# Key strengths broadcast by TensorE into PSUM, and inverse decays stored without their pair products

## The edit

In the first stage TensorE multiplies a broadcast column of the identity with `beta`, which puts one head's strengths on all 128 partitions of a PSUM bank; VectorE, between its second and third tap of the next head, multiplies the keys with them from there. The trip of the strengths through DRAM, their row tiles and the 16 GpSimd products are gone. GpSimd keeps the products for the pair partners. The pair products of the inverse decays go to tiles of their own in the first stage and are no longer stored, so that `ia` is half as large in SBUF and in DRAM (4 MB instead of 8 MB over the four groups), and two of four clearing memsets are gone. In the second stage ScalarE copies 16 of 32 columns of each group of `cols`, and GpSimd forms the pair products there, one product of 32 elements for each of 128 leaves; TensorE's transposes wait for them as well.

```diff
@@ -73,17 +73,17 @@
     nba = sb("nba", [P, H])
     wb, bb = sb("wb", [P, KT, H]), sb("bb", [H, 2])
     beta, valid = sb("beta", [H, S]), sb("valid", [H, S])
-    strength = [sb(f"strength{i}", [P, S]) for i in two]
     nones = sb("nones", [P, P])
     y = [sb(f"y{i}", [P, S]) for i in range(3)]
     ex = [sb(f"ex{i}", [P, S]) for i in range(HG)]
     pr = [sb(f"pr{i}", [P, S // 2]) for i in two]
+    j01, j23 = sb("j01", [P, STEPS, HG]), sb("j23", [P, STEPS, HG])
     j3, j4 = sb("j3", [P, STEPS, HG]), sb("j4", [P, STEPS, HG])
     kk, vr, ia, ke = ([], [], [], [])
     for i in two:
         kk.append(sb(f"kk{i}", [P, STEPS, LEAF, HG]))
         vr.append(sb(f"vr{i}", [P, STEPS, LEAF, HG]))
-        ia.append(sb(f"ia{i}", [P, STEPS, 2, LEAF, HG]))
+        ia.append(sb(f"ia{i}", [P, STEPS, LEAF, HG]))
         ke.append(sb(f"ke{i}", [P, STEPS, 2, LEAF, HG]))
     ac, ac_rows = sb("ac", [P, CHUNKS, H]), sb("ac_rows", [P, 2, P])
     al, dd, cio, qq, ident = (keep[n] for n in ("al", "dd", "cio", "qq", "ident"))
...
@@ -129,11 +129,6 @@
         load(0)
         load(1)
         hooks["masks"](sp)
-        sp.wait_ge(sig["beta"], 1)
-        sp.dma_start(scratch["beta"], beta[:, :]).then_inc(sig["beta_out"], 16)
-        sp.wait_ge(sig["beta_out"], 16)
-        for h in two:
-            sp.dma_start(strength[h][:, :], scratch["beta"][h:h + 1, :].broadcast_to([P, S])).then_inc(sig["strength"][h], 16)

         for hg in range(GROUPS):
             last = HG * hg + HG - 1
@@ -148,7 +143,7 @@
             if hg + 1 == GROUPS:
                 sp.wait_ge(sig["projected"], unit(Q, last) + 1)
                 hooks["other_groups"](sp)
-            sp.wait_ge(sig["pair"], 3 * hg + 2)
+            sp.wait_ge(sig["ia"], HG * hg + HG)
             out("ia", ia)
             if hg + 2 < GROUPS:
                 sp.wait_ge(sig["projected"], unit(Q, last) + 1)
@@ -173,6 +168,14 @@
                 pe.wait_ge(sig["ke"], h)
             pe.wait_ge(sig["ones"], 1)
             nc.tensor.matmul(ps[:, GB, 0:S // 2], nones[:, :], pr[h % 2][:, :], start=True, stop=True).then_inc(sig["g_mm"], 1)
+
+        def strength_rows(h):
+
+            if h == 0:
+                pe.wait_ge(sig["beta"], 1)
+            else:
+                pe.wait_ge(sig["kt"], h)
+            nc.tensor.matmul(ps[:, XB, :], ident[0:H, h:h + 1].broadcast_to([H, P]), beta[:, :], start=True, stop=True).then_inc(sig["strength_mm"], 1)

         def freed(u):

@@ -194,11 +197,14 @@
                     mm = nc.tensor.matmul(ps[:, u % BANKS, 0:n], w[hg % 2][:, what, k, hh, :], xT[:, k, lo:S],
                                           start=(k == 0), stop=(k == KT - 1))
                 mm.then_inc(sig["projected"], 1)
+                if what == Q:
+                    strength_rows(h)
                 if what == Q and h >= 2:
                     key_products(h - 2)
         key_products(H - 2)
         key_products(H - 1)

+        pe.wait_ge(sig["kt"], H)
         for _ in range(24):
             nc.tensor.matmul(ps[:, XB, 0:P], ident[:, :], ident[:, :], start=True, stop=True)

@@ -238,9 +244,6 @@
                 if h >= 1:
                     silu(what, h - 1)
                 last_tap(what, h)
-            if h >= 1 and h + 1 < H:
-                act.wait_ge(sig["kt"], h)
-                act.dma_start(strength[(h + 1) % 2][:, :], scratch["beta"][h + 1:h + 2, :].broadcast_to([P, S])).then_inc(sig["strength"][(h + 1) % 2], 16)
             if h % HG == 0:
                 for n in range(h, h + HG):
                     act.wait_ge(sig["projected"], unit(A, n) + 1)
@@ -274,6 +277,18 @@
             else:
                 ins.then_inc(sig["conv"], 1)

+        def decayed_keys(h):
+            hg, hh = divmod(h, HG)
+            par = hg % 2
+            dve.wait_ge(sig["silu"], 3 * h + 1)
+            dve.wait_ge(sig["strength_mm"], h + 1)
+            if hh == 0:
+                dve.wait_ge(sig["zeroed"], 2)
+                if 64 * (hg // 2 - 1) + 64 > 0:
+                    dve.wait_ge(sig["stored"][par], 64 * (hg // 2 - 1) + 64)
+            nc.vector.tensor_tensor(ke[par][:, :, 0, :, hh], kk[par][:, :, :, hh],
+                                         ps[:, XB, :].rearrange("p (m t) -> p m t", t=LEAF), ALU.mult).then_inc(sig["kt"], 1)
+
         def partner_keys(h):
             hg, hh = divmod(h, HG)
             par = hg % 2
@@ -287,14 +302,13 @@
             par = hg % 2
             dve.wait_ge(sig["a_exp"], h + 1)
             if j == 0:
-                dve.wait_ge(sig["zeroed"], 4)
                 if 64 * (hg // 2 - 1) + 64 > 0:
                     dve.wait_ge(sig["stored"][par], 64 * (hg // 2 - 1) + 64)
                 if 3 * (hg - 2) + 3 > 0:
                     dve.wait_ge(sig["vr"], 3 * (hg - 2) + 3)
                 if hg - 1 > 0:
                     dve.wait_ge(sig["cio"], hg - 1)
-            nc.vector.tensor_scalar(ia[par][:, :, 0, :, j], ex[h % HG][:, :].rearrange("p (m t) -> p m t", t=LEAF),
+            nc.vector.tensor_scalar(ia[par][:, :, :, j], ex[h % HG][:, :].rearrange("p (m t) -> p m t", t=LEAF),
                                          1.0, IA_MAX, ALU.add, ALU.min).then_inc(sig["ia"], 1)

         def leaf_decays(hg):
@@ -306,6 +320,8 @@
             dve.wait_ge(sig["y"], 3 * h + 2)
             tap(K, h, 2)
             tap(V, h, 2)
+            if h >= 1:
+                decayed_keys(h - 1)
             dve.wait_ge(sig["tap"], 6 * h + 1)
             tap(K, h, 1)
             dve.wait_ge(sig["tap"], 6 * h + 2)
@@ -328,25 +344,18 @@
                 inverse_decays(HG * hg + 2 * hh + 1)
             if hh == 3 and hg + 1 < GROUPS:
                 leaf_decays(hg)
+        decayed_keys(H - 1)
         partner_keys(H - 2)
         partner_keys(H - 1)
         leaf_decays(GROUPS - 1)

     def gpsimd(pool):
-        for tile in (ia[0], ke[0], ia[1], ke[1]):
+        for tile in (ke[0], ke[1]):
             nc.gpsimd.memset(tile[:, :, :, :, :], 0.0).then_inc(sig["zeroed"], 1)
         mul = lambda o, a, b: nc.gpsimd.tensor_tensor(o, a, b, ALU.mult)
-        def decayed_keys(h):
+        def pair_products(h):
             hg, hh = divmod(h, HG)
             par = hg % 2
-            pool.wait_ge(sig["silu"], 3 * h + 1)
-            pool.wait_ge(sig["strength"][h % 2], 16 * (h // 2) + 16)
-            if hh == 0:
-                pool.wait_ge(sig["zeroed"], 4)
-                if 64 * (hg // 2 - 1) + 64 > 0:
-                    pool.wait_ge(sig["stored"][par], 64 * (hg // 2 - 1) + 64)
-            nc.gpsimd.tensor_tensor(ke[par][:, :, 0, :, hh], kk[par][:, :, :, hh],
-                                         strength[h % 2][:, :].rearrange("p (m t) -> p m t", t=LEAF), ALU.mult).then_inc(sig["kt"], 1)
             pool.wait_ge(sig["kt"], h + 1)
             if h - 1 > 0:
                 pool.wait_ge(sig["g_mm"], h - 1)
@@ -357,33 +366,32 @@

             a = ia[hg % 2]
             pool.wait_ge(sig["ia"], 4 * hg + 4)
-            mul(a[:, :, 1, 0], a[:, :, 0, 0], a[:, :, 0, 1]).then_inc(sig["pair"], 1)
-            mul(a[:, :, 1, 2], a[:, :, 0, 2], a[:, :, 0, 3]).then_inc(sig["pair"], 1)
+            if 3 * (hg - 1) + 3 > 0:
+                pool.wait_ge(sig["vr"], 3 * (hg - 1) + 3)
+            mul(j01[:, :, :], a[:, :, 0], a[:, :, 1]).then_inc(sig["pair"], 1)
+            mul(j23[:, :, :], a[:, :, 2], a[:, :, 3]).then_inc(sig["pair"], 1)
             pool.wait_ge(sig["pair"], 3 * hg + 2)
             if hg > 0:
                 pool.wait_ge(sig["al"], hg)
-            mul(j4[:, :, :], a[:, :, 1, 0], a[:, :, 1, 2]).then_inc(sig["j4"], 1)
+            mul(j4[:, :, :], j01[:, :, :], j23[:, :, :]).then_inc(sig["j4"], 1)
+            mul(j3[:, :, :], j01[:, :, :], a[:, :, 2]).then_inc(sig["pair"], 1)

         def output_decays(hg):

-            a = ia[hg % 2]
-            if 3 * (hg - 1) + 3 > 0:
-                pool.wait_ge(sig["vr"], 3 * (hg - 1) + 3)
-            mul(j3[:, :, :], a[:, :, 1, 0], a[:, :, 0, 2]).then_inc(sig["pair"], 1)
-            last = ia[hg % 2][:, STEPS - OUT // LEAF:]
+            a, b = (x[:, STEPS - OUT // LEAF:] for x in (ia[hg % 2], j23))
             out = cio[:, hg]
             nc.gpsimd.memset(out[:, :, 3], 1.0)
-            nc.gpsimd.tensor_scalar(out[:, :, 2], last[:, :, 0, 3], 1.0, None, ALU.mult)
-            nc.gpsimd.tensor_scalar(out[:, :, 1], last[:, :, 1, 2], 1.0, None, ALU.mult)
-            mul(out[:, :, 0], last[:, :, 0, 1], last[:, :, 1, 2]).then_inc(sig["cio"], 1)
+            nc.gpsimd.tensor_scalar(out[:, :, 2], a[:, :, 3], 1.0, None, ALU.mult)
+            nc.gpsimd.tensor_scalar(out[:, :, 1], b, 1.0, None, ALU.mult)
+            mul(out[:, :, 0], a[:, :, 1], b).then_inc(sig["cio"], 1)

         def values(hg):

             a, v = ia[hg % 2], vr[hg % 2]
             pool.wait_ge(sig["pair"], 3 * hg + 3)
             pool.wait_ge(sig["silu"], 12 * hg + 11)
-            mul(v[:, :, 1], v[:, :, 1], a[:, :, 0, 0]).then_inc(sig["vr"], 1)
```

(58 more changed lines are left out.)

## What the kernel has to compute

```python
q = silu(_dwconv_causal(x @ Wq.T, ...))
k = silu(_dwconv_causal(x @ Wk.T, ...)) * SCALE      # (B, S, 16 heads, 128)
v = silu(_dwconv_causal(x @ Wv.T, ...))
a = sigmoid(x @ Wa.T + ba)                           # decay for each head and row
beta = sigmoid(x @ Wb.T + bb)                        # strength for each head and token

def step(St, inp):
    kt, qt, vt, at, bt = inp
    Sk = einsum('bhij,bhj->bhi', St, kt)
    err = Sk - vt
    Sn = at[..., None] * St - (bt[..., None] * err)[..., None] * kt[:, :, None, :]
    ot = einsum('bhij,bhj->bhi', Sn, qt)
    return (Sn, ot)
```

## The kernel as it stood

| | us |
|---|---|
| median of 3 runs | 743.72 (741.58 to 758.05) |
| the profiled execution's own time | 747.26 |
| its span, slowest core (core 1) | 745.4 |
| spans of the other cores | 722.9 to 743.8 |
| granted TensorE clock, core 1, mean | 0.944 |
| busy over the span: PE, DVE, ACT, POOL | 632.5, 509.4, 318.7, 417.8 |

### Its profile

How to read it: one execution, slowest core, us unless ns; L and a number is a source line. 1 busy time by engine, 2 the same in 40 slices (tenths; PEclk the granted TensorE clock), 3 DMA queues, 4 the chain that set the end, 5 groups by cost and what they waited for, 6 DMA issues and landing times.

```text
span 745.4 us, 16363 instructions; the slowest of 8 cores (722.9 to 745.4 us)
## 1 busy us (share of the span) xinstructions
PE 632.5 (85%) x6062; PEld 456.0 (61%) x6062; DVE 509.4 (68%) x1299; ACT 318.7 (43%) x983; POOL 417.8 (56%) x490
## 2 busy tenths in 40 slices
PE   3967787737889999999999999999998979799963
PEld 1433343325667777778778677776676656568653
DVE  3487868574447767757757768767777768756394
ACT  1566666542536554454444445444344433221100
POOL 7175848484267467667677677676384836441000
PEclk8999799976899999999999999999999999999996
DMA  8267999989552363263353242242121210070000
GB/s 251 65 171 221 218 224 207 198 207 339 202 179 92 109 200 114 72 199 123 106 197 111 91 157 86 72 157 80 65 87 58 87 57 2 2 310 3 0 1 7
DMA packets 57315, 95.50 MB, mean 128 GB/s; under 512 B 3570, under 2 KB 38259, under 8 KB 54804
## 3 DMA queue, kind: packets, MB, share of 16 engines
q1 hardware_dynamic: 55220, 90.78, 38.1%
q10 hardware_dynamic: 2016, 3.67, 4.1%
HBM read 65.83 MB, written 27.82 MB: 126 GB/s over the span
## 4 chain that ended last, share of the span: by engine, by line
PE 53%; DVE 10%; issue 4%; ACT 3%; POOL 2%; DVEq 0%; POOLq 0%
PE ps L695 18%; PE ps L690 5%; PE ps L680 4%; PE ps L737 4%; PE ps L701 3%; PE ps L758 2%; PE ps L706 2%; PE ps L719 2%; PE ps L743 2%; DVE p_top L1567 2%; DVE p_zw L1573 2%; DVE p_gp L1027 2%; PE ps L884 1%; ACT p_cols L920 1%; PE ps L1417 1%
## 5 line engine op out<-in xcount | busy, mean ns | idle before, releaser
L1190 POOL TENSOR_TENSOR p_wd<-p_wd,p_rows 128x128 f32<-128x128 f32 (+2 forms) x95 | 107.7, 1133 | 69.1 <-DVE p_wd L1027 69.1
L695 PE MATMUL ps<-p_wd,p_gp 128*128 128x128 f32 x672 | 112.3, 288 | 3.4 <-POOL p_wd L1190 3.4
L920 ACT ACTIVATE p_rows<-ps 128x256 f32<-128x256 f32 x128 | 51.5, 403 | 148.5 <-PE ps L680 148.5
L194 PE MATMUL ps<-p_xT,p_w 128*128 128x512 f32 (+1 forms) x256 | 104.7, 566 | 11.1 <-DVE p_y L271 6.2
L1027 DVE TENSOR_TENSOR p_gp<-ps,keep_mn 128x256 f32<-128x256 f32 x224 | 102.0, 491 | 6.8 <-PE ps L690 6.8
L271 DVE SCALAR_TENSOR_TENSOR p_y<-ps,p_cw,p_y 128x511 f32<-128x511 f32 (+2 forms) x144 | 79.1, 605 | 33.8 <-ACT p_y L218 33.5
L695 PEld LDWEIGHTS ps<-p_wd,p_gp 128*128 128x128 f32 x672 | 89.5, 192 | 17.9 <-issue 9.9
L194 PEld LDWEIGHTS ps<-p_xT,p_w 128*128 128x128 f32 x256 | 49.9, 208 | 68.2 <-issue 51.6
L1190 POOL TENSOR_TENSOR p_state<-p_state,p_decay 128x512 f32<-128x512 f32 x60 | 77.1, 1284 | 6.9 <-DMA p_decay<-scratch_ac 6.9
L1027 DVE TENSOR_TENSOR p_u<-ps,p_ru 128x128 f32<-128x128 f32 x128 | 37.2, 291 | 56.1 <-PE ps L695 54.9
L1190 POOL TENSOR_TENSOR p_ru<-p_rows 128x128 f32<-128x128 f32 x128 | 60.8, 476 | 23.1 <-ACT p_kt L920 22.3
(11 more groups left out here) (191 smaller groups left out, 1283.3 us busy)
## 6 DMA issues: line engine op xcount, KB each, us to landing
p_decay<-scratch_ac SPq DMA_DIRECT2D x15, 1024.0 KB, 5.5
p_w<-wpack SPq DMA_DIRECT2D x16, 512.0 KB, 12.1
p_ia<-scratch_ia SPq DMA_DIRECT2D x14, 512.0 KB, 3.7
p_ke<-scratch_ke SPq DMA_DIRECT2D x14, 512.0 KB, 4.6
scratch_ia<-p_ia SPq DMA_DIRECT2D x3, 2048.0 KB, 24.4
scratch_ke<-p_ke SPq DMA_DIRECT2D x3, 2048.0 KB, 19.2
p_strength<-scratch_beta ACTq DMA_DIRECT2D x14, 256.0 KB, 9.3
p_kk<-scratch_kk SPq DMA_DIRECT2D x14, 256.0 KB, 4.9
```

What stands on the lines that cost most here:

```text
L194: mm = nc.tensor.matmul(ps[:, u % BANKS, 0:n], w[hg % 2][:, what, k, hh, :], xT[:, k, lo:S], start=(k == 0), stop=(k == KT - 1))
L695: return nc.tensor.matmul(out, lhsT, rhs, start=False, stop=True, skip_group_check=True)
L920: copy = lambda o, i: nc.scalar.activation(o, i, ACT.Copy)
L1190: mul = lambda o, a, b: nc.gpsimd.tensor_tensor(o, a, b, ALU.mult)
```

## Measured

New time over old: 1.095, so slower.

The changed kernel takes 812.53 us (median of 4 runs, 810.94 to 816.80) against 748.51 us (median of 4 runs, 741.58 to 758.05) for the kernel before. The ratio is 1.095, with a 95% interval of 1.087 to 1.103: slower by 9.5%, or 70 us. The ratio leaves out two slow runs of the kernel before (753.31 and 758.05 us). The predicted time was 755 us, the range 740 to 768 us.

A forecast was written before the change was run, and what follows sets the result against it. The prediction took a VectorE-ScalarE ring to pace the first stage and TensorE, over 90% busy, the second. Sum: 743.7 + 16 - 4 - 3 + 3 = 755.7, say 755 us; range 740 to 768 us.

The forecast's parts named there:

- TensorE gets sixteen broadcasts, in gaps that it mostly has: First stage, TensorE: the sixteen added broadcasts of strengths fall into mostly existing gaps; no time was added for them.
- VectorE's product, inside the ring, 1.0 us per head and 16 us in all: First stage, VectorE: one more strided 512-element multiplication per head between second and third tap, 1.0 us each, 16 us added.
- the ring: First stage: VectorE's six taps, ScalarE's activations and scalings, then the next head's taps set the pace, 7.6 to 7.9 us.
- Given back: 4 us because two memsets go, 3 us by fewer bytes: Dropped memsets end the first inverse decays' 3.8 us wait; less DMA saves 3 us at group starts and between stages.
- the 4 us: First stage: gain from two of four memsets going, said to end the 3.8 us wait of the first inverse decays.
- GpSimd's pair products in the second stage, 3 us: Second stage: 128 small products, about 0.25 us each, on a nearly full GpSimd, with TensorE's preparation waiting; 3 us added.
- The way to the other side, full DMA queues set the pace and the time ends near 732 us: First stage and gap after: DMA sets the pace, 8 MB less outweighs VectorE's extra, near 732 us; no chance of its own.

## Looking back

### Why the prediction was wrong

The measured outcome: 812.5 us, slower than the kernel before by 9.5% (1.087 to 1.103 times its time). The main cause is a wait in TensorE's order in the first stage. The strengths of a head are broadcast into a single PSUM bank, and the broadcast for the next head must wait until VectorE has read the last one; it stood ahead of the next head's projections, and TensorE sat idle for 50.1 us ahead of its broadcasts. With only the broadcasts moved, behind the next head's V projection, that wait was 11.7 us and the kernel took 769.9 us, 42.6 us less with the same work. The second cause is a wait in GpSimd's order in the second stage: with the pair products put first in each step the kernel took 789.7 us, 22.9 us less. With both moves it took 748.8 us, a ratio of 1.000 (0.997 to 1.003) to the kernel before. The loss is order, not work; VectorE's added product does cost some 7 to 9 us of the first stage, and the second stage, with both moves, gives 4 us of that back.

Point by point:

- **"TensorE gets sixteen broadcasts, in gaps that it mostly has": the step that failed.** The work did fit: with fifteen of the sixteen broadcasts left out, the kernel took 775.1 us, no less than with all sixteen at the later place (ratios 1.036 and 1.034). But the prediction asked only what a broadcast takes, not what it waits for. Its wait makes a ring of three engines: VectorE's two taps and product, 2.4 us; TensorE's broadcast, key product and two projections, about 7 us; ScalarE's tap, 0.8 us. That is the 10.2 us between two bursts of taps in the stretch looked at, where 7.3 to 7.9 us were before; between the first two heads of each later group, where TensorE projects the decays as well, it was 18.7 us, where 11.3 to 13.8 us were. The first burst and the last were 188.1 us apart instead of 136.6 us. Both ends of the wait could be read from the diff: the same semaphore `kt` is raised by VectorE within head h and awaited by TensorE ahead of the projections of head h+1.
- **TensorE's clock: not in the sum at all.** Some 2 us behind a wait of 2.87 us the granted clock fell to 0.54 for some 3.7 us; a run of twelve matmuls took 5.74 us, against 4.04 us at a granted clock of 1.00. So about 1.7 us of the 10.2 us were the clock. Not all of that is new, as some heads of the kernel before ran low too: over the whole stage the 192 wide projection matmuls took 112.7 us instead of 97.4 us. With the broadcasts moved they took 94.9 us, so the clock came back with the order; no run holds the idle time and the clock apart.
- **VectorE's product, inside the ring, 1.0 us per head and 16 us in all: the price was right, the total too large.** It took 1.09 us. As the only change to the kernel before it added 1.0 us to nine of the fifteen distances between bursts of taps, so it did lie in the ring. But the others grew less or shrank: the first burst and the last were 9.1 us further apart and the first stage 6.8 us longer (the time 1.6%, 0.7 to 2.6%). The inverse decays also fell from 1032 to 787 ns when GpSimd's products were gone.
- **Given back: 4 us because two memsets go, 3 us by fewer bytes. The sum was near, the reading of the 4 us wrong.** The half of the change on the inverse decays alone began the second stage 5.8 us earlier. The prediction took the inverse decays' wait of 3.8 us for one of the first of them, on the memsets. But in the kernel before the memsets ended at 14.6 us, and the first inverse decay, at 26.80 us, had no idle time ahead of it. The wait is a single one, in the last group, until 138.29 us, just after ScalarE went on at 138.18 us upon a landed store of the `ke` tile; the program has both engines wait for the same stores, so it points to the DMA. It is gone in the half on the inverse decays, but also with VectorE's product as the only change, where all four memsets and all bytes stay. In the whole changed kernel the inverse decays waited 9.9 us, for ScalarE.
- **GpSimd's pair products in the second stage, 3 us: mis-sized by five.** Their price was right (0.25 us predicted, 0.27 us measured), and the prediction even named TensorE's new wait. But it priced the wait by the length of the operation, not by its place. The second stage became 15.5 us longer, and with the half of the change on the inverse decays alone 17.8 us. The waits of the line of transposes rose from 20.4 to 65.3 us and fell to 19.3 us when the pair products came first in a step.
- **The way to the other side, full DMA queues set the pace and the time ends near 732 us: it fell, but for the one wait above.** The whole kernel moved 83.0 MB instead of 95.5, and the mean DMA share in the first stage went from 0.83 (25 to 165 us) to 0.37 (25 to 217 us), yet the stage got 50 us longer. With the broadcasts moved the share was 0.52 (25 to 175 us), and the stage was still 6.2 us longer than before.
- **Direction and size.** Slower was right; 755 us and the range up to 768 us were not.

What is left of the first stage. With the broadcasts moved, or all but one left out, the second stage still begins 6.2 or 8.9 us later than before. This is VectorE's product in the ring: from the first burst of taps to the last it was 145.8 us with the broadcasts moved and 145.8 us with VectorE's product as the only change, against 136.6 us before. The 5.8 us that the half on the inverse decays gave alone did not come on top.

What stays open. The single wait of 3.8 us is gone both with VectorE's product alone and with the half on the inverse decays alone, so this gain counts only once; what else keeps the 5.8 us from adding was not taken apart. With the pair products made first the second stage takes 557.4 us, or 562.5 us with both moves, less than the 566.5 us of the kernel before. The gain does not lie in the pitch of the chunks, which is 28.6 us in both against 28.4 us before, but ahead of the first chunk's decays and behind the last one's. ScalarE's copies of `cols` are shorter (272 against 325 ns), but that this is the reason was not tested. The spans are those of each kernel's slowest core, and the cores of the kernel before differ by 22.5 us (722.9 to 745.4), so differences of a few us between stages of two kernels are uncertain.

### What to carry to other kernels

An instruction added to an engine with idle time is free only if what it waits for is over when the engine reaches it. For every new wait in a diff, find who raises the semaphore and where that stands in the other engine's order, before pricing the operation. A single buffer between two engines that work in order ties the producer's next piece to the consumer's place in the piece before; put the refill behind work that does not depend on it. A short operation that another engine waits for belongs ahead of the operations in its own queue that wait for somebody. The Trainium skill, "Perfetto Trace Analysis", section "Optimization Strategy", advises to find the gaps on the engine of interest and the semaphore that ends each; here that reading, TensorE's 50.1 us of idle time until VectorE had written `ke`, named the main cause, and the kernel with the broadcasts moved confirmed it.

### What the runs showed of the hardware

In nine of its fifteen waits in the changed kernel's first stage TensorE sat idle for 2.87 us, and at 10.2 us a head it worked for some 7 us between. In the head looked at the granted clock was then 1.00 for 1.9 us, 0.54 for about 3.7 us and 0.99; in the next one it fell to 0.55 and came back to 1.00. Behind the first of the waits of 4.5 us it was 0.50 at once, for 2.0 us. The mean over the heads was 0.84, against 0.90 before. A low mean clock alone did not make the stage long: with VectorE's product as the only change it was 0.81 (25 to 172 us), and the stage was only 6.8 us longer than before.

The time of VectorE's strided 512-element inverse decays changed with what GpSimd had to do. In the kernel before they took 631 to 1733 ns, on average 1032 ns. The mean was 1011 ns with only the decays' half of the change, so the smaller tile is not the reason; 787 ns with the key products moved from GpSimd to VectorE; and 637 ns in the changed kernel, where GpSimd was busy for 64 of 192 us of the heads, against 88 of 140 us before. Which of GpSimd's operations slow them was not tested.

VectorE's strided product took nearly the same with the strengths read from PSUM (1087 ns) as from SBUF (1102 ns), while a 512-element product from PSUM with plain access took 681 ns.
